# A transformer block's opening rebuilt: an order of work per engine, M in four quarters, six token slots, work given to GpSimd

### What is the reference?

```python
def reference(x, Wq, Wk, Wv, kernel, bias, a, b):        # x: 4 x 4096 x 1024, weights 1024 x 1024, rank 16
    xn = (x - mean(x)) / sqrt(var(x) + 1e-5)
    q, k, v = xn @ Wq.T, xn @ Wk.T, xn @ Wv.T
    qk = where(causal, (q @ k.T) / 32, -inf)
    attn = softmax(qk) @ v
    s = max(abs(kernel)) / 7
    w = clip(round(kernel / s), -8, 7) * s
    ffn = xn @ w + bias + (xn @ a) @ b
    return x + attn + ffn
```

### What does the change do?

Each of the three engines gets a list of its own, `TENSOR_ORDER`, `SCALAR_ORDER` and `VECTOR_ORDER`, in place of the common one. M is made in four passes of four banks in place of two of eight, and the last pass bank by bank (`mz`); the weights are laid out by quarter in memory and loaded in that order. Of the first 16 tiles GpSimd normalises every second one. Token tiles have six slots in place of four up to tile 15. The first four blocks' queries are made in two parts of two blocks. The quantise runs as three GpSimd passes per chunk and one add on VectorE, its data stand in the upper part of `xn`, and the weight's loads are issued by SyncE. Output products begin after `x6.1` in place of the end of block 5, 0 to 4 come in one row, 5 to 7 later than before, 13 and 14 after block 14, and 15 after block 15. Entries named `mo` are evictions of M, `st` statistics, `mx` score maxima, `e` exponentials, `lt` the row sums, `px` the final division, `ga` the quantise's scale.

```diff
+X_SLOT = [n % 6 if n < 16 else n % 2 for n in range(NT)]
...
+SHARED = 8
...
+M_PASS = ((0, 0, (0, 1, 2, 3)), (0, 1, (4, 5, 6, 7)), (1, 0, (0, 1, 2, 3)), (1, 1, (6, 7, 4, 5)))
...
+def q_place(k):
+    return (0, k // 8, k % 8) if k < 16 else (k // 8 - 1, 0, k % 8)
...
+TENSOR_ORDER = """
+ab0 ab1 ab2 ab3 ab4 ab5 ab6 ab7 m0 m1 m2 mz0 mz1 mz2 mz3 xt0 xt1 q0 xt2 q1 q2 xt3 q3 q4 xt4 q5 q6
+xt5 q7 q8 xt6 q9 q10 xt7 q11 q12 s0.0 q13 q14 xt8 s1.0 q15 xt9 t0.0 s2.0 x0.0 s2.1 s3.0 pt0 t1.0
+x1.0 s3.1 xt10 t2.0 xt11 t2.1 x2.0 pt1 x2.1 q16 xt12 q17 q18 xt13 q19 pt2 q20 q21 xt14 q22 xt15 q23
+t3.0 s4.0 s4.1 t3.1 x3.0 s4.2 x3.1 s5.0 t4.0 pt3 s5.1 t4.1 s5.2 x4.0 t4.2 x4.1 x4.2 s6.0 t5.0 pt4
+s6.1 t5.1 s6.2 x5.0 t5.2 x5.1 s6.3 x5.2 s7.0 s7.1 pt5 t6.0 s7.2 t6.1 x6.0 t6.2 x6.1 f0.0 w0.0 f0.1
+w0.1 f1.0 w1.0 f1.1 w1.1 f2.0 w2.0 f2.1 w2.1 xt16 f3.0 xt17 w3.0 xt18 f3.1 xt19 w3.1 xt20 f4.0 xt21
...
+x15.1 t15.3 x15.2 t15.4 x15.3 t15.5 x15.4 t15.6 x15.5 t15.7 x15.6 x15.7 f15.0 f15.1 pt15 w15.0 w15.1
...
+SCALAR_ORDER = """
+ab0 ab1 ab2 ab3 ab4 ab5 ab6 ab7 mo0.0 mo0.2 mo1.4 mo1.6 mo2.0 mo2.2 mo3.6 ln0 mo3.4 xt0 ln1 xt1 q0
+xt2 q1 ln2 q2 xt3 q3 q4 xt4 q5 ln3 q6 xt5 q7 q8 xt6 q9 ln4 q10 xt7 q11 q12 e0.0 q13 q14 al0 xt8 q15
+xt9 t0.0 e1.0 al1 e2.0 px0 t1.0 ln5 e2.1 px1 al2 e3.0 xt10 t2.0 xt11 t2.1 e3.1 ln6 px2 al3 q16 xt12
+q17 q18 xt13 ln7 q19 q20 q21 xt14 q22 gs0 xt15 q23 t3.0 gr0 ln8 e4.0 t3.1 e4.1 e4.2 al4 px3 t4.0
+e5.0 t4.1 e5.1 e5.2 t4.2 al5 px4 t5.0 e6.0 t5.1 e6.1 e6.2 t5.2 e6.3 al6 px5 e7.0 t6.0 e7.1 t6.1 e7.2
...
+VECTOR_ORDER = """
+ab0 ab1 ab2 ab3 ab4 ab5 ab6 ab7 mo0.1 mo0.3 mo1.5 mo1.7 st0.0 mo2.1 mo2.3 st0.1 mo3.7 st1.0 mo3.5
+nm0 st1.1 st2.0 nm2 st2.1 st3.0 nm4 st3.1 st4.0 nm6 st4.1 st5.0 nm8 sc0 mx0.0 sc1 al0 sc2 dg0 lt0
+mx1.0 sc3 al1 mx2.0 sc4 dg1 lt1 st5.1 pt0 mx2.1 nm10 al2 mx3.0 st6.0 dg2 lt2 mx3.1 st6.1 pt1 al3
+nm12 st7.0 dg3 lt3 st7.1 sc5 sc6 pt2 nm14 sc7 st8.0 gs0 st8.1 mx4.0 ga0 mx4.1 mx4.2 al4 dg4 lt4
+mx5.0 pt3 qd0 mx5.1 qd1 mx5.2 al5 qd2 dg5 lt5 mx6.0 pt4 qd3 mx6.1 mx6.2 qd4 mx6.3 al6 qd5 dg6 lt6
+mx7.0 qd6 pt5 mx7.1 mx7.2 qd7 nm16 nm17 st9.0 w0.0 st9.1 w0.1 nm18 nm19 w1.0 st10.0 w1.1 st10.1 w2.0
+nm20 nm21 w2.1 st11.0 st11.1 w3.0 nm22 nm23 w3.1 st12.0 st12.1 w4.0 nm24 w4.1 nm25 mx7.3 al7 st13.0
...
+    wk32 = [xn32[:, 8 * C + i * C:8 * C + (i + 1) * C] for i in range(NCH)]
...
+    xs = [xs_own[:, i * C:(i + 1) * C] for i in range(2)]
+    xs += [xnT32[:, 4 * 2048 + i * C:4 * 2048 + (i + 1) * C] for i in range(4)]
...
+        def m_product(q, k, dd):
+            rows, half, banks = M_PASS[q]
+            ci = 4 * rows + banks[k] % 4
+            return t.matmul(bank[banks[k]][:, :], chunks(wq_sb)[:, dd, ci * 128:(ci + 1) * 128],
+                            chunks(wk_sb)[:, dd, half * 512:(half + 1) * 512],
+                            start=(dd == 0), stop=(dd == NCH - 1))
...
+                        if dd == 0 and i < 2:
+                            t.wait_ge(v_ab if k % 2 else a_ab, 5 + 2 * i + k // 2)
+                        elif dd == 0:
+                            t.wait_ge(v_m if k % 2 else a_m, 1 + k // 2)
+                        mm = m_product(i, k, dd)
...
+            elif kind == "mz":
+                if i == 0:
+                    for n in range(4):
+                        t.wait_ge(d_wq[1][n], 16)
+                        t.wait_ge(d_wk[1][n], 16)
...
+                g, h, cc = q_place(i)
+                if cc == 0:
+                    t.wait_ge(a_xt, 8 * g + 4 if g else 2 * h + 2)
...
+                    if g == 0:
+                        own = tokens_T[:, h, ci, :].rearrange("p (i t) -> p i t", i=4)[:, 0:4:2, :]
+                        at = ps_o[i % 2][:, 0:256].rearrange("p (i t) -> p i t", i=2)
...
+                if i < SHARED:
+                    v.wait_ge(v_st, i + 1)
+                    v.tensor_scalar(out=negmean[i % 4][:, :], in0=mv[i % 4][:, 2:3], scalar1=-1.0,
+                                    scalar2=None, op0=ALU.mult).then_inc(v_ng, 1)
...
+                v.wait_ge(g_q3, i + 1)
...
+                v.tensor_tensor(out=weff[:, i * C:(i + 1) * C], in0=wk32[i],
+                                in1=weff[:, i * C:(i + 1) * C], op=ALU.add).then_inc(v_q, 1)
...
+        y.wait_ge(d_wq[1][2], 16)
...
+            if n == 9:
+                y.wait_ge(t_m, 16)
+                for i in range(4):
+                    y.dma_start(out=xn32[:, (8 + 2 * i) * C:(10 + 2 * i) * C],
+                                in_=d["wker"][:, 2 * i * C:(2 * i + 2) * C]).then_inc(d_ker[i], 16)
...
+        def second_tile(u):
+            L = LN_ORDER[2 * u + 1]
+            g.wait_ge(v_ng, u + 1)
+            g.wait_ge(a_rs, u + 1)
+            g.tensor_scalar(out=xn[:, L * C:(L + 1) * C], in0=xs[X_SLOT[2 * u + 1]],
+                            scalar1=negmean[u % 4][:, 0:1], scalar2=rstd[u % 4][:, 1:2],
+                            op0=ALU.add, op1=ALU.mult).then_inc(g_xn, 1)
...
+        def weights_in(name, at, half, sems):
+            for i in range(4):
+                g.dma_start(out=chunks(at)[:, 2 * i:2 * i + 2, half * 512:(half + 1) * 512],
+                            in_=rows(f"{name}{half}", 2 * i, 2, 512)).then_inc(sems[half][i], 16)
+                if name == "wq" and half == 0:
+                    g.dma_start(out=chunks(wk_sb)[:, 2 * i:2 * i + 2, 0:512],
+                                in_=rows("wk0", 2 * i, 2, 512)).then_inc(d_wk[0][i], 16)
+
+        weights_in("wq", wq_sb, 0, d_wq)
+        weights_in("wk", wk_sb, 1, d_wk)
+        weights_in("wq", wq_sb, 1, d_wq)
...
+        for u in range(7):
+            second_tile(u)
...
+        g.wait_ge(v_gs, 3)
+        for i in range(NCH):
+            g.tensor_scalar(out=wk32[i], in0=wk32[i], scalar1=iscol[:, 0:1], scalar2=MAGIC,
+                            op0=ALU.mult, op1=ALU.add).then_inc(g_q1, 1)
+            g.wait_ge(g_q1, i + 1)
+            g.tensor_scalar(out=wk32[i], in0=wk32[i], scalar1=MAGIC + 7.0, scalar2=MAGIC - 8.0,
+                            op0=ALU.min, op1=ALU.max).then_inc(g_q2, 1)
+            g.wait_ge(g_q2, i + 1)
+            g.tensor_scalar(out=wk32[i], in0=wk32[i], scalar1=-MAGIC, scalar2=scol[:, 0:1],
+                            op0=ALU.add, op1=ALU.mult).then_inc(g_q3, 1)
```

More of the change, by code:

```diff
@@ L47, in idx @@
     return CH0[p] + b
[L51 to L180, removed]
@@ L183, with q_done, vector_tiles @@
-UNITS = list(units())
+def q_place(k):
+    return (0, k // 8, k % 8) if k < 16 else (k // 8 - 1, 0, k % 8)
+def q_done(p):
+    return 8 * (1 + p // 2) if p < 4 else 8 * (p // 4 + 2)
+def vector_tiles(n):
+    return n // 2 + 1 if n < 2 * SHARED else n + 1 - SHARED
+TENSOR_ORDER = """
+ab0 ab1 ab2 ab3 ab4 ab5 ab6 ab7 m0 m1 m2 mz0 mz1 mz2 mz3 xt0 xt1 q0 xt2 q1 q2 xt3 q3 q4 xt4 q5 q6
+xt5 q7 q8 xt6 q9 q10 xt7 q11 q12 s0.0 q13 q14 xt8 s1.0 q15 xt9 t0.0 s2.0 x0.0 s2.1 s3.0 pt0 t1.0
+x1.0 s3.1 xt10 t2.0 xt11 t2.1 x2.0 pt1 x2.1 q16 xt12 q17 q18 xt13 q19 pt2 q20 q21 xt14 q22 xt15 q23
@@ new lines, with steps @@
+mx11.4 mx11.5 al11 dg11 lt11 w9.0 pt10 w9.1 w10.0 pt11 w10.1 mx12.0 mx12.1 w11.0 mx12.2 mx12.3
+mx12.4 mx12.5 w11.1 mx12.6 al12 dg12 lt12 mx13.0 mx13.1 mx13.2 mx13.3 mx13.4 mx13.5 mx13.6 al13 dg13
+lt13 mx14.0 mx14.1 pt12 mx14.2 mx14.3 mx14.4 mx14.5 mx14.6 mx14.7 al14 dg14 lt14 w12.0 w12.1 pt13
+mx15.0 mx15.1 mx15.2 mx15.3 mx15.4 mx15.5 mx15.6 mx15.7 al15 dg15 lt15 w13.0 pt14 w13.1 w14.0 w14.1
+pt15 w15.0 w15.1
+"""
+def steps(text):
+    for word in text.split():
+        kind = word.rstrip("0123456789.")
+        at = [int(n) for n in word[len(kind):].split(".")]
+        yield kind, at[0], at[1] if len(at) > 1 else 0
@@ L210, in build_nc @@
     weff = sb("weff", [128, NCH * C], BF16)
-    xs_own = [sb(f"xs{i}", [128, C], F32) for i in range(2)]
+    xs_own = sb("xs", [128, 2 * C], F32)
     xr = [sb(f"xr{i}", [128, C], F32) for i in range(2)]
@@ L229, in build_nc @@
     bst = [sb(f"bst{i}", [128, 24], F32) for i in range(2)]
-    mv = [sb(f"mv{i}", [128, 4], F32) for i in range(2)]
+    mv4 = sb("mv", [128, 16], F32)
+    mv = [mv4[:, 4 * i:4 * i + 4] for i in range(4)]
+    negmean4 = sb("negmean", [128, 4], F32)
+    negmean = [negmean4[:, i:i + 1] for i in range(4)]
     lnv = sb("lnv", [128, 2], F32)
-    rstd = [sb(f"rstd{i}", [128, 2], F32) for i in range(2)]
+    rstd4 = sb("rstd", [128, 8], F32)
+    rstd = [rstd4[:, 2 * i:2 * i + 2] for i in range(4)]
     epsc = sb("epsc", [128, 1], F32)
@@ L242, in build_nc @@
     wk_sb = xn[:, 24 * C:32 * C]
+    xn32 = xn.bitcast(F32)
+    wk32 = [xn32[:, 8 * C + i * C:8 * C + (i + 1) * C] for i in range(NCH)]
     xnT32 = xnT.bitcast(F32)
[L244 to L248, removed]
+    xs = [xs_own[:, i * C:(i + 1) * C] for i in range(2)]
+    xs += [xnT32[:, 4 * 2048 + i * C:4 * 2048 + (i + 1) * C] for i in range(4)]
+    pxt_early = xnT[:, 6 * 4096:8 * 4096]
     grow = pxt_last.bitcast(F32)[:, 0:128]
@@ L264, in tile_T, with q_of, m_home @@
         return tokens_T[:, L // 4, :, (L % 4) * 128:(L % 4 + 1) * 128]
+    qT0 = pxt_early[:, 4096:8192]
+    def q_of(p):
```

(181 more changed lines are left out.)

157 lines of the change are left out of this document (69 added, 88 removed).

### What did one profiled run look like?

One profiled execution on the slowest core, in us unless ns is written; L12 is line 12 of the kernel. 1 busy time (PEld: TensorE's weight loads), 2 busy tenths in 40 slices (PEclk: granted clock), 3 DMA queues, 4 the chain that ended last, 5 costly groups with the idle time before them and its releaser, 6 DMA issues.

```text
span 598.5 us, 8311 instructions; the slowest of 8 cores (593.4 to 598.5 us)
## 1 busy us (share of the span) xinstructions
PE 497.6 (83%) x2656; PEld 242.6 (41%) x2704; DVE 222.4 (37%) x438; ACT 187.0 (31%) x385; POOL 75.0 (13%) x85
## 2 busy tenths in 40 slices
PE   4993966175456999999999999899989999999994
PEld 1442433142223454444454445344444444544441
DVE  3046328706276631512434353620433132221301
ACT  3014243132344530530232434243242323323130
POOL 7100403000000003210412110200110102010000
PEclk9997898569695999999999999999999999999998
DMA  8984994441000222502222321120100101010000
GB/s 114 150 204 144 294 221 116 14 131 71 1 0 2 71 72 106 177 0 71 106 106 107 106 79 64 71 72 1 70 1 36 37 2 70 1 71 1 6 32 35
DMA packets 15640, 45.33 MB, mean 76 GB/s; under 512 B 1872, under 2 KB 4176, under 8 KB 15600
## 3 DMA queue, kind: packets, MB, share of 16 engines
q0 software_dynamic: 10416, 27.40, 17.6%
q1 hardware_dynamic: 4896, 17.34, 9.9%
q10 hardware_dynamic: 288, 0.07, 0.1%
HBM read 42.83 MB, written 8.39 MB: 86 GB/s over the span
## 4 chain that ended last, share of the span: by engine, by line
PE 73%; DVE 11%; issue 8%; ACT 6%; DMA 1%; DVEq 0%; ACTq 0%; POOL 0%; POOLq 0%
PE bank L416 17%; PE bank L384 17%; PE bank L371 10%; PE bank L443 9%; PE bank L435 7%; PE bank L334 5%; PE bank L349 3%; PE bank L402 2%; ACT xnT L477 2%; DVE negm L577 2%; DVE xn L567 2%; DVE bst L547 2%; DVE weff L650 1%; ACT ptb L505 1%; PE bank L318 1%
## 5 line engine op out<-in xcount | busy, mean ns | idle before, releaser
L416 PE MATMUL bank<-xn,ptb 128*128 128x512 bf16 x527 | 129.2, 384 | 5.7 <-ACT ptb L505 4.6
L384 PE MATMUL bank<-xnT,qT 128*128 128x512 bf16 (+1 forms) x560 | 129.3, 371 | 5.1 <-ACT xnT L477 4.1
L492 ACT ACTIVATE pr<-bank,negm 128x512 bf16<-128x512 f32 (+1 forms) x72 | 47.7, 663 | 217.8 <-DVE negm L577 212.9
L577 DVE TENSOR_REDUCE negm<-bank 128x1 f32<-128x512 f32 (+1 forms) x72 | 47.6, 662 | 155.8 <-PE bank L384 112.1
L384 PEld LDWEIGHTS bank<-xnT,qT 128*128 128x128 bf16 x576 | 55.5, 99 | 61.4 <-issue 7.1
L371 PE MATMUL bank<-xnT,m_sb 128*128 128x512 bf16 x256 | 61.8, 405 | 14.8 <-ACT qT L482 13.5
L416 PEld LDWEIGHTS bank<-xn,ptb 128*128 128x128 bf16 x544 | 50.6, 99 | 56.3 <-issue 9.7
L435 PE MATMUL bank<-weff,xnT 128*128 128x512 bf16 x246 | 58.3, 379 | 2.7 <-ACT qT L482 2.3
L349 PE MATMUL bank<-identb_s,xn 128*128 128x128 bf16 x256 | 23.6, 246 | 44.5 <-DVE xn L567 33.5
L713 POOL DMA_DIRECT2D out<-xr x16 | 9.1, 569 | 349.4 <-DVE xr L621 349.4
L678 POOL TENSOR_TENSOR xr<-xr,biasb_s 128x1024 f32<-128x1024 f32 x16 | 37.8, 2364 | 78.3 <-DMA xr<-xown 78.3
(11 more groups left out here) (63 smaller groups left out, 342.7 us busy)
## 6 DMA issues: line engine op xcount, KB each, us to landing
xs<-xall SPq DMA_DIRECT2D x24, 512.0 KB, 4.5
xr<-xown POOLq DMA_DIRECT2D x16, 512.0 KB, 3.8
out<-xr POOLq DMA_DIRECT2D x16, 512.0 KB, 3.0
xnT<-xall SPq DMA_DIRECT2D x8, 512.0 KB, 9.5
xnT<-wker POOLq DMA_DIRECT2D x6, 512.0 KB, 8.1
xn<-wq POOLq DMA_DIRECT2D x8, 256.0 KB, 12.9
wv_sb<-wvT POOLq DMA_DIRECT2D x2, 1024.0 KB, 28.2
xn<-wk POOLq DMA_DIRECT2D x8, 128.0 KB, 12.8
```

The source lines that it names most:

```text
L384: mm = t.matmul(ps_s[n % 2][:, 0:w], qT[:, cc * 512 + (p % 4) * 128:cc * 512 + (p % 4 + 1) * 128], tokens_T[:, b, cc, 0:w], start=(cc == 0 ...
L416: mm = t.matmul(ps_px[h][:, :], ptb[n % 2][:, k * 128:(k + 1) * 128], xn[:, L * C + h * 512:L * C + (h + 1) * 512], start=(L == 0), stop=( ...
L492: s.activation(out=pr[n % 8][:, 0:w], in_=ps_s[n % 2][:, 0:w], func=AF.Exp, bias=negm[p % 2][:, b:b + 1], scale=1.0, accum_out=lsum[p % 2] ...
L577: v.reduce_max(negm[p % 2][:, b:b + 1], ps_s[n % 2][:, 0:w], axis=AX.X, negate=True).then_inc(v_mx, 1)
```

### How fast was the old version?

| what | us |
|---|---|
| time, median of 3 runs | 600.88 (599.41 to 602.19) |
| the profiled execution: span of its slowest core | 598.5 |
| spans of its 8 cores | 593.4 to 598.5 |
| TensorE matmul busy in the span | 497.6 (83%) |
| VectorE busy | 222.4 (37%) |
| ScalarE busy | 187.0 (31%) |
| GpSimd busy | 75.0 (13%) |

### What happened to the run time?

Run time went down by 7.4%.

| | before | after |
|---|---|---|
| time, median | 601.46 us (599.41 to 602.19) | 556.97 us (554.87 to 559.05) |
| ratio, with its 95% interval | | 0.9256 [0.9223, 0.9289] |
| span of the slowest core in the profiled execution | 598.5 | 554.5 |
| spans of all cores | 593.4 to 598.5 | 537.4 to 554.5 |
| first output product begins (profiled core) | 215.5 | 181.1 |

A forecast was written before the change was run, and what follows sets the result against it. TensorE was taken to bound the kernel except in the opening, where the change's worth lies. Idle time 34 us, clock 8 us and final division about 2 us made 44 us: 600.9 - 44 = 557 us, between 538 and 580.

The forecast's parts named there:

- These are waits of order.: Opening: TensorE waits 30.0 us for the normalising and 13.5 us for a query eviction because engines' lists hold work in one row.
- The change takes work off VectorE.: VectorE loses eight normalisings (6.5 us) and sixteen quantise passes (12.0 us); GpSimd gets 24 chained passes in their place.
- six slots and queries that need two tiles in place of four: Opening: six slots and lists per engine let tokens run ahead, and queries need two tiles instead of four; no separate size.
- The query eviction's 13.5 us: Opening: TensorE waits 13.5 us for one query eviction that sits in ScalarE's order behind the first quantise steps.
- idle time in the opening: TensorE before the first output product: of 75.6 us idle, 7.4 stay; half the other 68, 34 us, goes.
- clock of a fuller TensorE, as busy time: TensorE's granted clock averages 0.84 in the opening; a fuller TensorE should win back some 8 us.
- the last division covered: End of the kernel: output products moved behind the last block cover the final division, about 2 us.
- The bound on the quantise: Opening: GpSimd's 24 passes at 2.36 us bound the quantise at 57 us, nearly hidden by four score blocks.
- The rival case: GpSimd's passes take over twice 2.36 us, quantising lasts about 120 us, time about 620 us; chance of slower 0.04.

### Why the prediction came out right, and where its reasons were not

**The main cause.** The 44.5 us were saved by the new order of the work, written as one list for each of the three engines, TensorE among them. With the three lists alone in the old kernel (M in halves, whole queries, four token slots, old loads, all work on its old engine) the time fell from 602.9 to 552.9 us, ratio 0.9174 [0.9141, 0.9207]. The whole change has 0.9256 [0.9223, 0.9289]. So everything else in it (work on GpSimd, M in quarters, half queries, six slots, new loads) together gains nothing; by the two ratios, from separate comparisons, it costs 0.8%, some 5 us. The quantise on GpSimd is the likely place: with it back on VectorE and ScalarE the changed kernel has 0.9180 [0.9136, 0.9224], with the normalising back 0.9247 [0.9191, 0.9304]. A common list in a better order wasn't tried. So the runs show that the order carries the gain, not that it takes three lists.

**"These are waits of order."** Right. The old list put token tiles behind weight maxima, tile products and quantise passes, and the engines stood: TensorE was busy for 37.3 of the 80 us from 100 to 180 us, VectorE for 42.7. After the change TensorE is busy for 62.2, with the lists alone for 65.0.

**"The change takes work off VectorE."** True, and the gain does not need it. The prediction named 6.5 and 12.0 us of relief beside the order, as if both fed the gain. With both pieces of work back on VectorE and ScalarE in the changed kernel the time is 551.7 us, 0.9188 [0.9143, 0.9233]. With the work moved in the old order it is 597.6, 0.9914 [0.9881, 0.9947], some 5 us. VectorE was busy for 105.7 of the opening's 218 us, so it had room for all of its own work. The prediction also named six slots and queries that need two tiles in place of four: the kernel with the three lists alone has neither.

**Which engine's order.** The prediction did not ask. Reordering VectorE's and ScalarE's lists by hand around TensorE's longest waits gave 0.9792 [0.9709, 0.9875], a fourth of what the three lists give. The query eviction's 13.5 us shrank to 4.1, but TensorE's waits for transposed tiles from ScalarE grew from 9.3 to 18.2 us and those for transposed probabilities from 7.6 to 13.5. The largest of them, 6.1 us, stood behind the quantise's casts in ScalarE's list. With the three lists alone, transposes stand between query products and the scores of block 4 begin at 120 us in place of 165. The two hand-made lists are not the change's two lists and made waits of their own, so how much TensorE's order does alone isn't shown.

**The sum.** The forecast was 34 us of the opening's idle time, 8 us from the clock and 2 us from the last division, 44 in all. The total fits; the terms fit the typical core, and two of them less well the slowest, which sets the time:

| term | predicted | slowest core | median of the eight cores |
|---|---|---|---|
| idle time in the opening | 34 | 36.6 (75.6 - 39.0) | 32.0 (70.9 to 38.9) |
| clock of a fuller TensorE, as busy time | 8 | 1.3 (497.6 to 496.3) | 8.9 (498.9 to 490.0) |
| the last division covered | 2 | 1.6, the wait that is gone at the end | |
| other idle time after the opening | 0 | 4.5 | |

In the last column the opening ends at each core's own first output product. On the slowest core the terms are 44.0 us: 42.7 from idle time (100.9 to 58.2) and 1.3 from busy time. The idle time after the opening went there from 25.3 to 19.2 us, and only 1.6 of these 6.1 us are the division; in the median over the cores it went from 24.9 to 18.6. The prediction had 2 us for all of it. The 8 us for the clock were right for most cores and wrong for the one that sets the time, whose granted clock is 0.952, where the others have 0.962 to 0.975. On that core the clock fell short of its term by 6.7 us, and 2.6 us more in the opening and 4.5 us that were in no term made up for it: that the total came out there is luck. "Half of the idle time goes" was a guess of size, too, and no row stood behind it.

**The bound on the quantise.** The prediction took 2.36 us for each of the 24 passes, from GpSimd's additions with two inputs, so 57 us. With one input per pass it measured 34.9. The 57 us were an upper bound, and the score blocks hid the passes: the first output product did not wait. The rival case, passes over twice 2.36 us and 620 us in all, did not come near: the mean was 1.3 us.

**What stayed.** The largest wait of the changed opening, 12.3 us, is again one of standing in line. ScalarE waits for the scale's write before it reads it back, with the exponentials of block 4 behind it, and VectorE waits for the scale with score maxima behind it. ScalarE's group of the changed kernel, 117 to 142 us, whose idle time is 18.8 us:

```profile
L461 ACT ACTIVATE lnv<-mv,epsc 128x2 f32<-128x2 f32 x1 | 0.3, 295 | 18.8 <-DMA scr_h<-gcol 18.8
```

Issuing the 3 MB of loads that ran ahead of the write after the scale's return did not change the time (558.6 us, 0.9233 [0.9173, 0.9294]). Moving the entry behind the exponentials wasn't tried.
